# LayerNorm 2 transposed ahead of a down unit, first q/k rows placed by 0/1 products, filling reordered

### What does this kernel compute?

```python
mod = swish(c) @ w_mod + b_mod
sh_msa, sc_msa, g_msa, sh_mlp, sc_mlp, g_mlp = split(mod, 6, axis=1)
xn = ln(x) * (1 + sc_msa[:, None, :]) + sh_msa[:, None, :]
qkv = (xn @ w_qkv + b_qkv).reshape(B, N, 3, NH, HD).transpose(2, 0, 3, 1, 4)
q, k, v = qkv[0], qkv[1], qkv[2]
q, k = ln(q, g_q), ln(k, g_k)
attn = softmax(einsum('bhqd,bhkd->bhqk', q, k) * HD ** -0.5, axis=-1)
o = einsum('bhqk,bhkd->bhqd', attn, v).transpose(0, 2, 1, 3).reshape(B, N, H) @ w_proj + b_proj
x = x + g_msa[:, None, :] * o
xn2 = ln(x) * (1 + sc_mlp[:, None, :]) + sh_mlp[:, None, :]
h = gelu(xn2 @ w1 + b1, approximate=True)
x = x + g_mlp[:, None, :] * (h @ w2 + b2)
```

### What does the change do?

LayerNorm 2's transposes of the pass come ahead of the third down unit, the older sequence's next down unit comes ahead of the wait for the split rows, ScalarE's part comes ahead of its table load, and VectorE's statistics come ahead of the third split. The first group of q/k rows (block 0) of sequences 0 and 1 is placed in PSUM by products with a matrix of zeros and ones (`place`) and copied from there; all other rows are stacked through SyncE's queue. In the filling and in passes 0 and 1 the order of products, transposes, reads, weight splits and loads is new, and some tiles and banks change. The core of the diff:

```diff
             def stack(n):
                 sp.wait_ge(s_qkl, BLOCKS * n + BLOCKS)
-                for k in range(BLOCKS):
+                for k in range(1 if n < EARLY else 0, BLOCKS):
                     sp.wait_ge(s_score, scored_before(n, k))
                     stack_rows(sp, s_stk[k], k, 2, Q_HI, K_LO)
                     stack_rows(sp, s_stk[k], k, 1, Q_LO, K_HI)
-                    if n >= STACK_SPLIT:
-                        stack_rows(sp, s_stk[k], k, 0, Q_HI, K_HI)
+                    stack_rows(sp, s_stk[k], k, 0, Q_HI, K_HI)
...
                 if p == 0:
+                    sp.wait_ge(s_rowmm, 3)
+                    sp.dma_start(raw_w2[:, :, :], w2.rearrange("(k p) n -> p k n", p=P)).then_inc(s_w2raw, 16)
+                    sp.wait_ge(s_rows, 6)
+                    sp.wait_ge(s_gb2, 1)
+                    sp.dma_start(mod_scratch[:, :, :], mod_rows[:, 0:ROWS, :]).then_inc(s_stored, 16)
+                    sp.wait_ge(s_stored, 16)
+                    load_scale(0, 3)
+                    load_residual(0)
+                    load_scale(1, 0)
+                    load_gate2(0)
...
             ln_power(0, 0)
             ln_power(0, 1)
-            stack_high(0)
             ln_power(0, 2)
...
+            def place_rows(n):
+                if n == 0:
+                    pe.wait_ge(s_place, 1)
+                pe.wait_ge(s_qkl, BLOCKS * n + BLOCKS)
+                for c, parts in enumerate(((Q_HI, Q_LO), (K_HI, K_LO))):
+                    two = placed_bank(n, c)
+                    for at, width in ((0, 512), (512, BLOCKS * SEQ - 512)):
+                        for i, part in enumerate(parts):
+                            last = nc.tensor.matmul(psum[0:PLACED, two + at // 512, 0:width], place[:, 2 * c + i, :],
+                                                    qk_parts[:, part, :, :].rearrange("p b n -> p (b n)")[:, at:at + width],
+                                                    start=(i == 0), stop=(i == 1))
+                    last.then_inc(s_placed, 1)
+
             def scores(p, u):
-                if u % BLOCKS == 0:
-                    pe.wait_ge(s_stk[u // BLOCKS], stacked(p))
-                    pe.wait_ge(s_stkh[u // BLOCKS], stacked_high(p))
+                if u == 0 and p < EARLY:
+                    pe.wait_ge(s_placed_q, p + 1)
+                    pe.wait_ge(s_placed_k, 2 * p + 2)
+                elif u % BLOCKS == 0:
+                    pe.wait_ge(s_stk[u // BLOCKS], stacked(p, u // BLOCKS))
                 if u >= 2 and (u != 3 or p == 1):
...
@@ -542,21 +546,21 @@
                 last = row_product(psum[:, 4 + kind, 0:H], 2, kind)
             last.then_inc(s_bcmm, 1)
             pe.wait_ge(s_v, 1)
+            pe.wait_ge(s_mod2, 32)
+            for kind in range(2, 4):
+                last = mod_rows_product(kind, 4 + kind)
+            last.then_inc(s_rowmm, 1)
+            pe.wait_ge(s_rows, 4)
             for half in range(2):
                 qkv(1, 0, half)
+            pe.wait_ge(s_v, 2)
+            qkv(1, 1, 0)
             qk_transpose(0, 0)
             qk_transpose(0, 1)
             pe.wait_ge(s_scale[0], 48)
             qk_transpose(0, 2)
-            pe.wait_ge(s_v, 2)
-            for half in range(2):
-                qkv(1, 1, half)
-            pe.wait_ge(s_v, 3)
-            for kind in range(4, 6):
-                last = mod_rows_product(kind, kind + 1)
-            last.then_inc(s_rowmm, 1)
-            pe.wait_ge(s_v, 4)
-            ln_transpose(0, 2)
+            qkv(1, 1, 1)
+            place_rows(0)
             pe.wait_ge(s_flag, 1)
             needs_shift = pe.value_load(flag[0:1, 0:1], min_val=0, max_val=1)
 
...
                 if older:
+                    down(p - 2, MU - 2)
                     pe.wait_ge(s_xs[1], p)
                 scores(p, 1)
                 if older:
-                    down(p - 2, MU - 2)
                     down(p - 2, MU - 1)
                 scores(p, 2)
+                if p == 0:
+                    pe.wait_ge(s_v, 4)
+                    ln_transpose(0, 2)
+                    pe.wait_ge(s_exp, 2)
+                    for kind in range(4, 6):
+                        last = mod_rows_product(kind, 2 * kind - 3)
+                    last.then_inc(s_rowmm, 1)
                 values(p, 0)
                 if p == 0:
                     pe.wait_ge(s_xs[0], 3)
                 if older:
                     pe.wait_ge(s_yg, TILES * (p - 1))
                 scores(p, 3)
-                if p == 1:
-                    pe.wait_ge(s_pg, TILES)
-                    ln_transpose(1, 0)
                 scores(p, 4)
+                if p == 0:
+                    pe.wait_ge(s_rows, 6)
                 if p == 1:
                     scores(p, 5)
                     values(p, 1)
-                    scores(p, 6)
-                    pe.wait_ge(s_xs[1], 1)
-                    qkv(p + 2, 0, 0)
-                    qkv(p + 2, 0, 1)
-                    scores(p, 7)
+                    pe.wait_ge(s_pg, TILES)
+                    ln_transpose(1, 0)
                 else:
                     if ahead:
                         qkv(p + 2, 0, 0)
@@ -629,55 +635,66 @@
                     if ahead:
                         qkv(p + 2, 0, 1)
                     values(p, 1)
-                    scores(p, 6)
-                    scores(p, 7)
-                if p == 0:
-                    values(p, 2)
+                scores(p, 6)
+                scores(p, 7)
+                if ahead and p >= 2:
+                    pe.wait_ge(s_v, TILES * (p + 2) + 1)
+                    qkv(p + 2, 1, 0)
+                values(p, 2)
+                if p == 1:
+                    pe.wait_ge(s_xs[1], 1)
+                    qkv(p + 2, 0, 0)
+                    qkv(p + 2, 0, 1)
+                if ahead and p >= 2:
+                    qkv(p + 2, 1, 1)
+                values(p, 3)
+                if more:
                     pe.wait_ge(s_exp, UNITS * p + UNITS - 1)
                     qk_transpose(p + 1, 0)
                     qk_transpose(p + 1, 1)
-                if ahead:
+                if p == 1:
                     pe.wait_ge(s_v, TILES * (p + 2) + 1)
                     qkv(p + 2, 1, 0)
-                if p >= 1:
-                    values(p, 2)
-                if ahead:
                     qkv(p + 2, 1, 1)
-                values(p, 3)
-                if more and p >= 1:
-                    pe.wait_ge(s_exp, UNITS * p + UNITS - 1)
-                    qk_transpose(p + 1, 0)
-                    qk_transpose(p + 1, 1)
                 for t in range(TILES):
                     attn_transpose(p, t)
                 if p == 1:
                     pe.wait_ge(s_w["w1"], 1)
                     pe.wait_ge(s_w2, 1)
+                if p == 0:
+                    pe.wait_ge(s_v, TILES * (p + 2) + 1)
+                    qkv(p + 2, 1, 0)
                 if mlp:
                     up(m, 0)
                 if more:
                     pe.wait_ge(s_qkl, BLOCKS * (p + 1) + 1)
                     qk_transpose(p + 1, 2)
-                if ahead:
+                if p >= 1 and ahead:
                     pe.wait_ge(s_v, TILES * (p + 2) + 2)
                 o_transpose(p, 0)
                 o_transpose(p, 1)
+                if p == 0:
+                    qkv(p + 2, 1, 1)
+                    place_rows(1)
                 if mlp:
                     up(m, 1)
-                if p + 3 < SEQS:
+                if p >= 1 and p + 3 < SEQS:
                     pe.wait_ge(s_qkl, BLOCKS * (p + 1) + BLOCKS)
                     ln_transpose(0, p + 3)
                 project(p, 0)
                 project(p, 1)
+                if p == 0:
+                    pe.wait_ge(s_v, TILES * (p + 2) + 2)
+                    ln_transpose(0, p + 3)
                 if mlp:
                     up(m, 2)
                     down(m, 0)
                     up(m, 3)
                     down(m, 1)
                     up(m, 4)
-                    down(m, 2)
                     pe.wait_ge(s_pg, TILES * p + 2)
                     ln_transpose(1, p)
+                    down(m, 2)
             last_m = SEQS - 1
             down(last_m - 1, MU - 2)
             down(last_m - 1, MU - 1)
...
+            def read_placed_q(n):
+                act.wait_ge(s_placed, 2 * n + 1)
+                act.wait_ge(s_score, BLOCKS * n)
+                at = 512 * placed_bank(n, 0)
+                nc.scalar.activation(qkT[0:PLACED, 0, 0, :, :].rearrange("p b n -> p (b n)"), flat[0:PLACED, at:at + BLOCKS * SEQ],
+                                     ACT.Copy).then_inc(s_placed_q, 1)
...
+            def read_placed_k(n):
+                act.wait_ge(s_placed, 2 * n + 2)
+                at = 512 * placed_bank(n, 1)
+                nc.scalar.activation(qkT[HALF:PLACED, 0, 1, :, :].rearrange("p b n -> p (b n)"), flat[HALF:PLACED, at:at + BLOCKS * SEQ],
+                                     ACT.Copy).then_inc(s_placed_k, 1)
+
```

(187 more changed lines are left out.)

43 lines of the change are left out of this document (11 added, 32 removed).

### What does the profiler show before the change?

How to read it: one execution, slowest core, us unless ns; L and a number is a source line. 1 busy time by engine, 2 the same in 40 slices (tenths; PEclk the granted TensorE clock), 3 DMA queues, 4 the chain that set the end, 5 groups by cost and what they waited for, 6 DMA issues and landing times.

```text
span 358.6 us, 6496 instructions
## 1 busy us (share of the span) xinstructions
PE 312.6 (87%) x2400; PEld 258.6 (72%) x2400; DVE 228.3 (64%) x553; ACT 208.8 (58%) x350; POOL 39.3 (11%) x78
## 2 busy tenths in 40 slices
PE   2997839944989899998999899989998899879995
PEld 1465616643669786996699768977797589659995
DVE  3678680868857758764868387748474777335632
ACT  6088346634676558655874586567647673764340
POOL 3010400040003000300030002200030021000000
PEclk9999887966899989998999899989999999999999
DMA  7970158446314431445125410550046125510020
GB/s 215 244 232 3 46 150 259 139 117 170 106 33 114 146 114 38 117 140 139 42 63 150 146 41 18 146 172 17 35 128 167 47 57 148 160 45 2 1 51 33
DMA packets 22059, 37.54 MB, mean 105 GB/s; under 512 B 4016, under 2 KB 14746, under 8 KB 22024
## 3 DMA queue, kind: packets, MB, share of 16 engines
q1 hardware_dynamic: 19720, 31.77, 30.9%
q0 software_dynamic: 2304, 5.31, 5.6%
HBM read 18.72 MB, written 2.42 MB: 59 GB/s over the span
## 4 chain that ended last, share of the span: by engine, by line
PE 76%; DVE 7%; ACT 5%; issue 5%; DMA 3%; SPq 1%; POOL 1%; DVEq 0%; ACTq 0%
PE psum L404 31%; PE psum L510 18%; PE psum L463 9%; PE psum L451 6%; PE psum L437 4%; PE psum L385 3%; PE psum L412 2%; PE psum L474 2%; ACT prob L748 2%; DMA qkT<-qk_parts 2%; DMA raw_mod<-in_b_mod 1%; SPq L224 1%; PE psum L414 1%; POOL qkT L224 1%; ACT xs_tail_mlp L708 1%
## 5 line engine op out<-in xcount | busy, mean ns | idle before, releaser
L748 ACT ACTIVATE prob<-psum 128x1024 f32<-128x1024 f32 x64 | 63.1, 1020 | 36.4 <-PE psum L451 35.6
L451 PE MATMUL psum<-qkT 55*128 55x256 f32 x256 | 30.3, 339 | 22.0 <-DVE xs_tail_mlp L933 8.9
L764 ACT ACTIVATE hidden<-psum 128x512 f32<-128x512 f32 (+1 forms) x40 | 21.9, 548 | 45.0 <-PE psum L404 45.0
L510 PE MATMUL psum<-w_hi,hid_hi 128*128 128x288 f32 x144 | 46.8, 325 | 0.0
L451 PEld LDWEIGHTS psum<-qkT 55*128 55x128 f32 x256 | 20.0, 203 | 36.6 <-issue 16.3
L510 PE MATMUL psum<-w_hi,hid_lo 128*128 128x288 f32 x144 | 46.1, 320 | 0.0
L510 PE MATMUL psum<-w_lo,hid_hi 128*128 128x288 f32 x144 | 45.9, 319 | 0.0
L1023 DVE TENSOR_TENSOR hid_lo<-hidden,hid_hi 128x512 fp32r<-128x512 f32 (+1 forms) x40 | 25.5, 637 | 23.4 <-ACT hid_hi L764 23.4
L224 POOL DMA_DIRECT2D qkT<-qk_parts x48 | 24.1, 510 | 123.8 <-ACT qk_parts L742 123.8
L463 PE MATMUL psum<-prob,v_ext 128*32 128x256 f32 x512 | 36.0, 401 | 1.4 <-ACT prob L748 1.0
L510 PEld LDWEIGHTS psum<-w_hi,hid_hi 128*128 128x128 f32 x144 | 30.7, 213 | 0.8
(11 more groups left out here) (151 smaller groups left out, 663.8 us busy)
## 6 DMA issues: line engine op xcount, KB each, us to landing
qkT<-qk_parts SPq DMA_DIRECT2D x96, 108.0 KB
qkT<-qk_parts POOLq DMA_DIRECT2D x48, 108.0 KB, 3.9
x_ln<-in_x SPq DMA_DIRECT2D x8, 288.0 KB, 4.9
scale_rows_mlp<-mod_scratch SPq DMA_DIRECT2D x8, 288.0 KB, 4.3
gate<-mod_scratch SPq DMA_DIRECT2D x16, 144.0 KB, 3.5
x_res<-in_x SPq DMA_DIRECT2D x8, 288.0 KB, 4.1
out<-y SPq DMA_DIRECT2D x8, 288.0 KB, 2.2
scale_rows_qkv<-mod_scratch SPq DMA_DIRECT2D x5, 288.0 KB, 3.7
```

The source lines that it names most:

```text
L451: last = nc.tensor.matmul(psum[:, two + j, kt * SEQ:(kt + 1) * SEQ], qkT[rows, u // BLOCKS, 1, u % BLOCKS, kt * P:(kt + 1) * P], qkT[rows, ...
L510: last = nc.tensor.matmul(psum[:, t, 0:H], a[:, i % HBUFS, tok], w[:, f, :], start=(f == 0 and n == 0), stop=(f == FT - 1 and n == 2))
L748: nc.scalar.activation(prob[:, u % 4, :].rearrange("p (c n) -> p c n", c=2), psum[:, score_bank(p, u):score_bank(p, u) + 2, :], ACT.Exp).t ...
L764: last = nc.scalar.activation(dst[:, i % HBUFS, 0:n], psum[:, 4 + i % 2, 0:n], ACT.Gelu_apprx_tanh)
```

### What were the times without the change?

| | |
|---|---|
| time, median of 3 runs | 360.61 us (359.35 to 365.12) |
| the profiled execution's own time | 360.35 us |
| its span | 358.6 us |
| mean granted TensorE clock | 0.942 |
| TensorE matmuls busy | 312.6 us, 87% |
| VectorE busy | 228.3 us, 64% |
| ScalarE busy | 208.8 us, 58% |
| chain that ended last | PE 76%, DVE 7%, ACT 5%, issue 5%, DMA 3% |

### What happened to the run time?

New time over old: 0.938, so faster.

| | before | after |
|---|---|---|
| time, median | 360.45 us (359.35 to 365.12) | 338.44 us (337.24 to 339.88) |
| the profiled execution's own time | 360.35 us | 339.45 us |
| its span | 358.6 us | 337.7 us |
| mean granted TensorE clock | 0.942 | 0.951 |
| TensorE matmuls busy | 312.6 us, 87% | 307.0 us, 91% |

The ratio of the times is 0.938, 95% interval 0.932 to 0.945: the kernel became 6.2% faster. How often the clock falls differs from one execution of the same kernel to the next, so single times of a kernel spread by 2 to 10 us, and a stretch has to be read together with its PEclk.

What follows compares the result with a forecast made beforehand. TensorE was taken to bound the kernel from the third pass on, busy 36.0 of 37.5 us. From 360.6 us, 14 us for the later passes and 8 us for the start gave 338.6, predicted as 339 us, range 332 to 349.

Steps and rivals of the forecast that it cites:

- The turn of the pass: From the third pass on, new order removes the wait for LayerNorm 2's split rows and its clock dip: 14 us counted.
- the start: Filling and first passes: earlier first scores and earlier rounded weights, less work moved into the first pass: net 8 us.
- the half clock behind them: Down units right behind the wait run mostly at 1.2 GHz instead of 2.4; this should vanish with the wait.
- 6 x 1.5 + 4 x 1.7 = 15.8 us: Later passes: six waits of 1.5 us and four clock dips of 1.7 us removed, of which 14 us were counted.
- exps that start later: ScalarE: exps now start after the table load, so 14 us of the 15.8 us gain were counted.
- The single dip: Down units behind the wait: 18 matmuls took 4.11 us, where 12 take 1.60 us ahead of it; 1.7 us lost.
- The number of passes with a dip: Four passes were counted as having a clock dip behind the wait, at 1.7 us each.
- More than 3 us of matmuls over a wait of 1.5 us: Two down units, one behind LayerNorm 2's transposes, one between first score unit and wait, should make the wait vanish.
- The risk that the forecast named: Exps behind a later table load become every pass's wait, clock still falls, first pass waits for scale rows: 361 us.
- first scores 7 us earlier by placing: Start: eight placing matmuls (about 1.5 us) and two reads (about 1 us each) replace the stacking transfers.
- 2 us from weights rounded earlier: Start: rounding weights earlier may bring 2 us more.
- 1 us given back: First pass: second placement, LayerNorm transposes and modulation products add about 4 us of TensorE, partly in idle time.

### Why the prediction came out near the measured time, and where its terms were off

The forecast was 339 us (332 to 349) as 360.6 - 14 - 8; the kernel took 338.4 us. The turn of the pass gave 16.0 us where 14 were counted, and the start 4.9 us where 8 were. The two errors are of opposite sign and nearly cancel, so that the sum lies so close is partly luck.

**The main cause: the turn of the pass.** The forecast said that the 8.9 us of waits for LayerNorm 2's split rows and the half clock behind them would both vanish. They did. Applied alone to the kernel before, the turn's new order took it from 364.4 to 347.3 us (ratio 0.953, 0.946 to 0.961), and passes 2 and 3 from 37.49 to 34.57 us. In the changed kernel's profile passes 2 to 7 lost 16.0 us of the 20.9 us.

**Its size was held back for a cost that did not come.** The forecast's own terms gave 6 x 1.5 + 4 x 1.7 = 15.8 us, and 14 were counted, for exps that start later. The profile shows 16.0 us by other parts: 1.4 us of wait in six passes and 1.5 us of dip in five. The single dip was put too high: the eighteen matmuls that took 4.11 us at half clock were set against 2.4 us, the rate of a down unit ahead of the wait, but at full clock they took 2.59 us with the older down unit back behind the second score unit. The number of passes with a dip was put too low. The exps behind the table load cost nothing in the passes where TensorE was busy for 34.57 of 34.57 us.

**"More than 3 us of matmuls over a wait of 1.5 us" counted one move too many.** With the older sequence's down unit put back behind the second score unit the kernel took 338.96 us, beside 338.44, and its passes 34.36 us instead of 34.57: the down unit behind the transposes covers the wait by itself, and the second move costs 0.2 us a pass. With the transposes put back instead it took 344.25 us. There the wait was covered too, but ScalarE, whose copies now stand ahead of its table load, waited 1.59 us for the transposes, the exps began 2.9 us instead of 1.3 us behind the first scores, and a pass took 0.9 us longer, as TensorE waited for the exps ahead of scores and values. The risk that the forecast named (exps behind a later table load) is real in that order, and the transposes' early place is what avoids it.

**The clock.** The forecast took the dips to follow from the idle time. With both moves undone the wait came back at 8.9 us, but only two of six passes dipped, and its executions spread from 345.4 to 355.1 us; with the idle time filled by matmuls of no use the clock stayed at 1.00 in all six and the executions lay between 344.2 and 346.7 us. So the idle time opens the door to a dip and does not bring one each time. The Trainium skill, in "TensorE: Matmul & The Clock Gate", section "The HAM clock gate", says that the gate sets the clock by how busy the engine has recently been and runs free of the kernel, so that one kernel sees it differently from run to run. The runs agree: six equal waits of 1.5 us were followed by five dips in the kernel before and by two in the kernel with the moves undone, and that kernel's executions had mean clocks from 0.937 to 0.970.

**The start gave 4.9 us, not 8.** It was put together from first scores 7 us earlier by placing, 2 us from weights rounded earlier, and 1 us given back. Part of the miss is the clock: the profiled execution of the changed kernel had TensorE at 0.60 from 20 to 26 us, the kernel before had it at 1.00. In the kernel with the filled wait, whose code up to the end of pass 1 is the changed kernel's but for the place of the last transposes, the clock stayed at 1.00 there, and pass 2 began at 117.06 us: 6.5 us earlier than before.
- The first scores came 9.4 us earlier in that kernel (42.6 us, before 52.0), close to the 9 us forecast, but by other parts. The q/k rows were ready at 39.7 us instead of 40.9; whether the earlier weights did that was not tested. From the first q/k rows to the first scores it took 2.9 us with placing, 11.1 us before, and 8.0 us without placing but with all stacking transfers in SyncE's queue. So placing alone is worth about 5 us there, not 7, and the other 3 us came with the transfers' new queue and order.
- Passes 0 and 1 gave back 2.8 us (2.9 in the kernel with the filled wait), not 1. The mis-sized term is here. Without placement pass 0 took 33.4 us instead of 35.8 and pass 1 37.7 instead of 38.6, so of the 5.3 us by which placement brings the first scores forward 2.0 us were left at pass 2. The kernel without placement took 340.2 us, ratio 0.937 (0.929 to 0.944), which cannot be told from 0.938 with it.
- Most of the start's gain is that of the other edits. Without placement pass 2 began 4.5 us earlier than in the kernel before (119.0 against 123.5 us). In whole times the kernel with all but the placement took 340.2 us and that with the turn's order alone 347.3 us in the same runs, 7.1 us apart; how much of that is the clock, which stood at 0.50 from 20 to 26 us in the latter's profile, stays open.

Pass 0 ends with a wait of 5.0 us for the split of sequence 3's first LayerNorm, so VectorE's queue decides there. Two of its lines in the kernel after (start us, us, operation):

```profile
71.21 0.95 DVE L1028 CAST qkT<-psum 54x768 fp32r<-54x768 f32 x1 [0.83 <-PE psum L443]
72.08 0.93 DVE L959 SCALAR_TENSOR_TENSOR z_qkv<-x_ln,ln_mv_qkv,scale_rows_qkv 128x288 f32<-128x288 f32 x2
```

The read of the second placement and the wait for its matmuls, 0.95 + 0.83 = 1.78 us, stand right ahead of that LayerNorm's scaling. Without the placement the stretch from the last attention read to the end of the split is 1.6 us shorter. That this read is the main cost in pass 0 is read from the traces; a kernel with the first placement alone was not run. Behind that wait TensorE ran at half clock for the first 13 us of pass 1, without placement for 10 us and before the change for 6 us. TensorE's busy time in pass 1 rose with it, from 35.1 to 37.1 us for the same number of matmuls within one, so the clock is part of what pass 1 gave back; no run shows how large a part.

### What carries over to other kernels?

When one engine is busy for nearly all of a pass, look at its one recurring wait and move work of the same engine that is ready (here a down unit of 1.6 us) between the producer of what it waits for and the wait; and let the engine in the middle do its part of that chain first, which needs the producer early as well. Count an idle gap on TensorE at more than its length (here 1.4 us, and 1.45 us more where the clock fell behind it), but not as a certainty. An earlier start is worth only what the next fixed chain lets through: first scores 5.3 us earlier left 2.0 us at pass 2. Compare two profiles of a start only if the clock was the same in both: here the execution with half clock from 18 to 25 us began pass 2 1.5 us later than one of the same order without it.

### What was not expected of the hardware?

- Equal gaps of 1.5 us on TensorE were followed by half clock, for about 3.5 us each, in five of six passes of one kernel and in two of six of another; the latter's executions differed by up to 9.7 us, not all of it by these dips.
- A table load on ScalarE took 1.28 us and the exps began 0.13 us after it, beside the small activation that the kernel places behind it (157.26 to 157.39 us). The Trainium skill, in "ScalarE: Activation LUTs", section "What ACT_TABLE_LOAD costs", gives about 1283 ns for the load, which the trace agrees with, and a drain of about 1380 ns on top of it for every switch, which this trace does not show: the copies ahead of the load ended at 155.97 us, 0.01 us before it.
- Six stacking transfers in one SyncE queue landed earlier after the rows were ready (8.0 us) than four there and two in GpSimd's (11.1 us). Whether the queue itself or the order decides was not tested: before, GpSimd had also issued the high rows of the two later groups by 43.5 us.
